# A selective scan on eight cores: one state in four is multiplied by C on GpSimd in place of being transposed

## The edit

In each group of four states, the fourth (states 3, 7, 11 and 15 of a step) is called kept. It gets no DMA transpose. GpSimd multiplies it in place, in `hb`, by C broadcast over the partitions (`times_C`), and TensorE adds the product to `pY_t` with the identity as weights, in two matmuls of 512 columns (`do_y_kept`). Kept states use two buffers of `hb` of their own, the other three states use three of `hb` and three of `hT`. The C of the kept states is made as rows by a matmul at the small projections, stored to DRAM through a corner of `ysb`, and loaded as a broadcast once per window. In GpSimd's list the making of `dt` and `dtu` now comes ahead of the statistics of the second layer norm, and the last builds of the diagonals come after `ysb` times silu(z).

```diff
+NT = 12
+NH = 3
-        CD = sb("CD", [128, NS, NTB, 128], BF16)
+        CD = sb("CD", [128, NT, NTB, 128], BF16)
+        Cbc = sb("Cbc", [128, 4, T], BF16)
-        hb = sb("hb", [128, NH, T], BF16)
+        hb = sb("hb", [128, 5, T], BF16)
...
+        def kept(n):
+            return n % 4 == 3
+        def t_count(g):
+            s, n = divmod(g, NS)
+            return NT * s + 3 * (n // 4) + n % 4
+        def hb_of(g):
+            return (0, 4)[g // 4 % 2] if kept(g % NS) else 1 + g % 4
...
             def turn_h(g):
+                tc = t_count(g)
                 sync.wait_ge(vS, g + 1)
-                if g >= NH:
-                    sync.wait_ge(pY, g - NH + 1)
-                sync.dma_start_transpose(out=hT[g % NH][:], in_=hb[:, g % NH, :]).then_inc(qH[g % NH], 16)
+                if tc >= NH:
+                    sync.wait_ge(pY, tc - NH + 1)
+                sync.dma_start_transpose(out=hT[tc % NH][:], in_=hb[:, hb_of(g), :]).then_inc(qH[tc % NH], 16)
...
+            def do_y_kept(b):
+                tensor.wait_ge(gH, b + 1)
+                for h in range(2):
+                    hs = slice(h * 512, (h + 1) * 512)
+                    ins = tensor.matmul(pYt[:, hs], identb[:], hb[:, hb_of(4 * b + 3), hs], start=False, stop=(b % 4 == 3))
+                ins.then_inc(pYK, 1)
...
-                    if 0 <= 16 * s + n - LAG:
+                    if 0 <= 16 * s + n - LAG and not kept((n - LAG) % NS):
                         do_y(16 * s + n - LAG)
+                    if s >= 0 and n in (8, 13):
+                        do_y_kept(4 * s + (n - 8) // 5)
+                    if s >= 1 and n in (1, 2):
+                        do_y_kept(4 * s - 3 + n)
...
                     if n == 4 and s >= 1:
-                        scalar.wait_ge(pY, 16 * s)
+                        scalar.wait_ge(pY, NT * s)
+                        scalar.wait_ge(pYK, 4 * s)
...
             def scan(g):
-                if g >= NH:
-                    vector.wait_ge(qH[g % NH], 16 * (g // NH))
+                tc = t_count(g)
+                if kept(n) and g >= 8:
+                    vector.wait_ge(pYK, g // 4 - 1)
+                if not kept(n) and tc >= NH:
+                    vector.wait_ge(qH[tc % NH], 16 * (tc // NH))
...
+            def times_C(b):
+                s, k = divmod(b, 4)
+                gpsimd.wait_ge(vS, 4 * b + 4)
+                if s < NSTEP - NJ:
+                    gpsimd.wait_ge(vK, NTB + b + 1)
+                if s % NJ == 0:
+                    gpsimd.wait_ge(qCB, 16 * (4 * (s // NJ) + k + 1))
+                h = hb[:, hb_of(4 * b + 3), :]
+                gpsimd.tensor_tensor(out=h, in0=h, in1=Cbc[:, k, :], op=ALU.mult).then_inc(gH, 1)
...
                     gpsimd.tensor_copy(out=xs[:, 0:3], in_=hist[:, pj, 0:3]).then_inc(gK, 1)
+                if s >= 1:
+                    times_C(4 * s - 1)
...
-                if j == 0 and 1 <= s < NSTEP:
-                    build(w, 14, 20)
...
+                if 0 <= s < NSTEP:
+                    times_C(4 * s)
+                if j == 0 and 1 <= s < NSTEP:
+                    build(w, 14, 20)
                 if turn:
                     build(w + 1, 3, 6)
-                if t2 is not None:
-                    gpsimd.wait_ge(aS2, t2 + 1)
-                    row_stats(st2, gT2)
-                    seq += 1
                 if more:
                     gpsimd.wait_ge(aDT, p + 1)
                     gpsimd.tensor_tensor(out=dt[p % 2][:], in0=dt[p % 2][:], in1=dtu[:], op=ALU.add).then_inc(gDT, 1)
                     gpsimd.wait_ge(gDT, p + 1)
                     gpsimd.tensor_tensor(out=dtu[:], in0=dt[p % 2][:], in1=ut[:], op=ALU.mult).then_inc(gDTU, 1)
+                if 0 <= s < NSTEP:
+                    times_C(4 * s + 1)
+                if t2 is not None:
+                    gpsimd.wait_ge(aS2, t2 + 1)
+                    row_stats(st2, gT2)
+                    seq += 1
...
                 if turn:
                     build(w + 1, 10, 14)
+                if 0 <= s < NSTEP:
+                    times_C(4 * s + 2)
```

More of the change, by code:

```diff
@@ L22 @@
 NB = NG // 4
-NH = 4
+NT = 12
+NH = 3
 LAG = 3
@@ L53, in build_nc @@
     h_xnT = dscr("h_xnT", [128, NK, L], BF16)
+    h_C = dscr("h_C", [NW, 4, T], BF16)
     h_yg = dscr("h_yg", [128, NJ, L], BF16)
@@ L66, in sb @@
             return ent(nc.sbuf_tensor(name, shape, dtype))
-        pX, pY, pXS, pCV, pDT, pLN, pZ, pOU, pT = [sem(n) for n in (
-            "pX", "pY", "pXS", "pCV", "pDT", "pLN", "pZ", "pOU", "pT")]
+        pX, pY, pYK, pXS, pCV, pDT, pLN, pZ, pOU, pT = [sem(n) for n in (
+            "pX", "pY", "pYK", "pXS", "pCV", "pDT", "pLN", "pZ", "pOU", "pT")]
         aC, aE, aXS, aU, aDT, aZ, aYS, aOA, aOB, aST, aRS, aSM, aS2, aR2, aSQ, aV, aFR = [sem(n) for n in (
@@ L74, in build_nc @@
             "vC", "vS", "vK", "vTI", "vXN", "vBD", "vR", "vT2", "vO")]
-        gK, gHU, gDT, gDTU, gYG, gBD, gTI, gXN, gR, gT2, gO, gSEQ, gXB, gFF, gLN, gDD, gCD = [sem(n) for n in (
-            "gK", "gHU", "gDT", "gDTU", "gYG", "gBD", "gTI", "gXN", "gR", "gT2", "gO", "gSEQ", "gXB", "gFF", "gLN", "gDD", "gCD")]
+        gK, gHU, gDT, gDTU, gYG, gBD, gTI, gXN, gR, gT2, gO, gSEQ, gXB, gFF, gLN, gDD, gCD, gH = [sem(n) for n in (
+            "gK", "gHU", "gDT", "gDTU", "gYG", "gBD", "gTI", "gXN", "gR", "gT2", "gO", "gSEQ", "gXB", "gFF", "gLN", "gDD", "gCD", "gH")]
         qC, qCW, qWS, qXW, qXL, qLN, qWx, qWz = [sem(n) for n in (
@@ L82, in build_nc @@
         qXS = [sem("qXSa"), sem("qXSb")]
-        qH = [sem("qHa"), sem("qHb"), sem("qHc"), sem("qHd")]
+        qH = [sem("qHa"), sem("qHb"), sem("qHc")]
         qYS = [sem("qYSa"), sem("qYSb")]
@@ L131, in build_nc @@
         dA = [sb("dA_" + c, [128, T], F32) for c in "abc"]
-        hb = sb("hb", [128, NH, T], BF16)
-        hT = [sb("hT_" + c, [128, NTB, 128], BF16) for c in "abcd"]
+        hb = sb("hb", [128, 5, T], BF16)
+        hT = [sb("hT_" + c, [128, NTB, 128], BF16) for c in "abc"]
         carry = sb("carry", [128, NJ * NS], F32)
         ysb = sb("ysb", [128, T], F32)
+        Cev = ysb[0:4, 0:64].bitcast(BF16)
         ygt = sb("ygt", [128, NJ, 128], BF16)
@@ L180, in later_phase, with carry_of @@
             return ("x", s + 2) if s + 2 < NSTEP else (None, None)
+        def kept(n):
[5 more added lines that the diff above has]
+            return (0, 4)[g // 4 % 2] if kept(g % NS) else 1 + g % 4
+        def carry_of(g):
+            j, n = g // NS % NJ, g % NS
+            return j * NS + n // 4 * 4 + hb_of(g) - n // 4 % 2
         NOQ = (NW - 1) * NJ
@@ L186, in tok, with h_C_of @@
             return slice(i * 128, (i + 1) * 128)
+        def h_C_of(i):
+            return h_C[i // NTB][:, tok(i % NTB)]
         def xin_of(i):
@@ L280, in _, with cbc_load @@
                 sync.dma_start(out=h_xnT[:, :, tok(i)], in_=xnT[:, :, tok(i)]).then_inc(qXS[0], 16)
+                if i >= 1:
+                    sync.wait_ge(aSM, i)
+                    sync.dma_start(out=h_C_of(i - 1), in_=Cev).then_inc(qCS, 16)
+            sync.wait_ge(aSM, NTB)
+            sync.dma_start(out=h_C_of(NTB - 1), in_=Cev).then_inc(qCS, 16)
+            def cbc_load(w, k):
+                sync.wait_ge(qCS, 16 * NTB * (w + 1))
+                if w >= 1:
+                    sync.wait_ge(gH, 4 * (NJ * w - 1) + k + 1)
+                src = h_C[w, k:k + 1, :].to_broadcast([128, T])
+                sync.dma_start(out=Cbc[:, k, :], in_=src).then_inc(qCB, 16)
             def wo_load(l):
@@ L322, in wz_load @@
                     sync.dma_start(out=wz[:], in_=h_Wz[p % NJ].rearrange("p (k c) -> p k c", c=128)).then_inc(qWzl, 16)
+            for k in range(4):
+                cbc_load(0, k)
             for s in range(-1, NSTEP):
@@ L340, in _ @@
                 for n in range(NS):
-                    if s >= 0:
+                    if s >= 0 and not kept(n):
                         turn_h(16 * s + n)
+                    if s >= 0 and j == NJ - 1 and w + 1 < NW and n in (10, 14):
+                        cbc_load(w + 1, (n - 10) // 4)
+                    if s >= 1 and j == 0 and n in (2, 6):
+                        cbc_load(w, 2 + (n - 2) // 4)
                     if q is not None and q % 2 == 0 and n in (13, 15):
@@ L349, in _ @@
                         wo_load((n - 5) // 2)
-                    if q is not None and q % 2 == 0 and n == (7 if j == 0 else 1):
+                    if q is not None and q % 2 == 0 and n == (10 if j == 0 else 1):
                         t = q // 2
@@ L396, in _ @@
                         sync.dma_start(out=xnT[:], in_=h_xnT[:, :, (w + 1) * T:(w + 2) * T]).then_inc(qXW, 16)
-                    if n == 14 and ts is not None:
+                    if n == 13 and ts is not None:
                         sync.wait_ge(aSM, ts + 1)
+                        sync.dma_start(out=h_C_of(ts), in_=Cev).then_inc(qCS, 16)
                         sync.dma_start(out=h_dt[ts // NTB][:, tok(ts % NTB)], in_=dte[:]).then_inc(qDS, 16)
```

(57 more changed lines are left out.)

20 lines of the change are left out of this document (11 added, 9 removed).

## The program it belongs to

```python
xn = _layernorm(x)
x_s, z, B_s, C_s, dt = split(xn @ W_in.T)          # 2048, 2048, 16, 16, 64 columns
x_s = _silu(causal_conv4(x_s) + conv_b)
dt = softplus(dt @ W_dt.T + b_dt)
def step(h, inp):                                  # over the tokens; h is 2048 x 16
    dA = jnp.exp(dt_t[..., None] * A)
    h = dA * h + dt_t[..., None] * b_t[:, None, :] * u_t[..., None]
    y = jnp.einsum('bdn,bn->bd', h, c_t)
    return (h, y)
y = (ys + x_s * D) * _silu(z)
out = _layernorm(xn + y @ W_out.T) * ln_g + ln_b
return x + out + (xn @ CB.T) * (SCB / 127) + bias
```

## Baseline

| | before |
|---|---|
| median of 3 runs | 3189.87 us |
| the profiled execution, its own time | 3186.96 us |
| its span in the trace (slowest core) | 3185.4 us |
| busy: PE, DVE, ACT, POOL | 2287.1 us (72%), 2452.0 us (77%), 2244.6 us (70%), 1313.7 us (41%) |
| the scans on DVE (line 848), one | 2.26 to 2.35 us, 1024 of them |
| packets of the DMA queue that SyncE feeds, as a share of 16 engines' span | 78.1% |
| the queue that GpSimd feeds | 10.5% |
| DMA packets, and those under 512 B | 1380896, 1319072 |
| DMA transposes of states; of all tiles | 1024; 1120 |
| chain of work that ended last | ACT 25%, issue 18%, PE 16%, DMA 15%, DVE 12%, POOL 8%, SPq 5% |

### Its profile

How to read it: one execution, slowest core, us unless ns; L and a number is a source line. 1 busy time by engine, 2 the same in 40 slices (tenths; PEclk the granted TensorE clock), 3 DMA queues, 4 the chain that set the end, 5 groups by cost and what they waited for, 6 DMA issues and landing times.

```text
span 3185.4 us, 64076 instructions; the slowest of 8 cores (3139.9 to 3185.4 us)
## 1 busy us (share of the span) xinstructions
PE 2287.1 (72%) x21376; PEld 1571.9 (49%) x21376; DVE 2452.0 (77%) x1337; ACT 2244.6 (70%) x2594; POOL 1313.7 (41%) x1176
## 2 busy tenths in 40 slices
PE   2666667767577777777757887877757877778768
PEld 1444445545455555555435555555545555555534
DVE  3777777788687888887757888878767878788756
ACT  4666677668577778887657777877757777678732
POOL 0622322222753443434573344444494444443332
PEclk9877888888788999999878899889888899999879
DMA  6689989997999999999959999999868999998894
GB/s 136 110 155 150 154 156 156 143 144 141 174 175 183 175 182 183 183 199 187 191 109 174 203 200 179 193 187 187 187 128 173 185 173 181 172 169 176 167 203 126
DMA packets 1380896, 537.28 MB, mean 169 GB/s; under 512 B 1319072, under 2 KB 1319328, under 8 KB 1380384
## 3 DMA queue, kind: packets, MB, share of 16 engines
q1 hardware_dynamic: 1358080, 457.08, 78.1%
q0 software_dynamic: 22496, 76.10, 10.5%
HBM read 203.55 MB, written 57.41 MB: 82 GB/s over the span
## 4 chain that ended last, share of the span: by engine, by line
ACT 25%; issue 18%; PE 16%; DMA 15%; DVE 12%; POOL 8%; SPq 5%; ACTq 1%; DVEq 0%; POOLq 0%
DVE hb L848 11%; DMA hT_c<-hb 6%; PE pM_t L485 6%; PE pY_t L478 3%; ACT dA_a L729 3%; ACT L729 3%; ACT dA_c L729 3%; ACT dA_b L729 3%; SPq L299 3%; POOL CD L937 3%; ACT L692 2%; DMA hT_d<-hb 2%; ACT L683 2%; DMA hT_b<-hb 2%; DMA hT_a<-hb 2%
## 5 line engine op out<-in xcount | busy, mean ns | idle before, releaser
L848 DVE TENSOR_TENSOR_SCAN hb<-dA_a,carry,pX_b 128x1024 bf16<-128x1024 f32 x128 | 298.6, 2333 | 93.8 <-ACT dA_a L729 71.6
L848 DVE TENSOR_TENSOR_SCAN hb<-dA_c,carry,pX_b 128x1024 bf16<-128x1024 f32 x128 | 298.6, 2333 | 85.1 <-ACT dA_c L729 66.0
L485 PE MATMUL pM_t<-xnT,wx 128*128 128x512 bf16 x1024 | 314.6, 451 | 67.9 <-ACT dtu L767 41.2
L848 DVE TENSOR_TENSOR_SCAN hb<-dA_b,carry,pX_b 128x1024 bf16<-128x1024 f32 x128 | 298.6, 2333 | 77.9 <-ACT dA_b L729 66.0
L848 DVE TENSOR_TENSOR_SCAN hb<-dA_a,carry,pX_a 128x1024 bf16<-128x1024 f32 x128 | 299.1, 2337 | 61.9 <-DMA hT_c<-hb 29.0
L848 DVE TENSOR_TENSOR_SCAN hb<-dA_b,carry,pX_a 128x1024 bf16<-128x1024 f32 x128 | 299.1, 2337 | 59.0 <-DMA hT_c<-hb 25.4
L848 DVE TENSOR_TENSOR_SCAN hb<-dA_c,carry,pX_a 128x1024 bf16<-128x1024 f32 x128 | 299.1, 2337 | 53.7 <-DMA hT_c<-hb 29.0
L485 PE MATMUL pM_t<-xnT,wz 128*128 128x512 bf16 x1024 | 285.4, 416 | 9.8 <-ACT ff L744 9.8
L459 PE MATMUL pX_b<-BD,dtuT_a 128*128 128x128 bf16 x2048 | 169.8, 230 | 136.3 <-DVE hb L848 136.3
L729 ACT ACTIVATE dA_b<-dt_b,A_neg 128x1024 f32<-128x1024 bf16 x171 | 195.9, 1146 | 99.2 <-DVE hb L848 98.8
L459 PE MATMUL pX_b<-BD,dtuT_b 128*128 128x128 bf16 x2048 | 174.2, 234 | 124.0 <-DVE hb L848 124.0
(11 more groups left out here) (198 smaller groups left out, 5834.2 us busy)
## 6 DMA issues: line engine op xcount, KB each, us to landing
ygt<-h_yg SPq DMA_DIRECT2D x28, 512.0 KB, 5.2
xres<-x POOLq DMA_DIRECT2D x28, 512.0 KB, 8.4
wo_a<-h_WoU SPq DMA_DIRECT2D x25, 512.0 KB, 4.8
wo_b<-h_WoU SPq DMA_DIRECT2D x25, 512.0 KB, 4.8
wo_c<-h_WoU SPq DMA_DIRECT2D x25, 512.0 KB, 4.8
wo_d<-h_WoU SPq DMA_DIRECT2D x25, 512.0 KB, 5.0
wo_e<-h_WoU SPq DMA_DIRECT2D x25, 512.0 KB, 4.9
wo_f<-h_WoU SPq DMA_DIRECT2D x25, 512.0 KB, 5.2
```

Source lines behind the costliest of these rows:

```text
L485: ins = tensor.matmul((M0, M1)[h], wt[:, k, :], xnT[:, k, h * 512:(h + 1) * 512], start=(k == 0), stop=(k == NK - 1))
L848: vector.tensor_tensor_scan(out=hb[:, g % NH, :], data0=dA[g % 3][:], data1=pXt[g % 2][:], initial=first, op0=ALU.mult, op1=ALU.add).then_ ...
```

## Forecast, written ahead of the run

It took a ring of VectorE, ScalarE, TensorE and transposes, loosest at the DMA, to set the pace. 100 us of VectorE's waits plus 40 us of late dA, less 40 us for late products, left about 100 us: 3090 us, range 3010 to 3210.

## On the chip

The edit saved 1.1% of the run time.

| | before | after |
|---|---|---|
| median of 4 runs each | 3188.80 us | 3155.88 us |
| ratio to before | | 0.9894 (95%: 0.9856 to 0.9931) |
| the profiled execution; its span | 3186.96; 3185.4 us | 3149.35; 3147.7 us |
| span, median of the eight cores | 3157.0 us | 3127.7 us |

The change makes the kernel faster by 1.1%, about 33 us, a third of the 100 us forecast. First the page of after: span, busy time, DMA queue, and the new products on GpSimd (busy us, mean ns of one, idle before and its releasers).

A forecast was written before the change was run, and what follows sets the result against it.

The forecast's parts named there:

- the sum's credit side: Loop of states: 100 us back from VectorE's waits for transposes, plus some 40 us of dA late behind pY.
- three buffers of transposed states cost nothing: Transposed states' buffers: a buffer is still reused after four states, so three buffers cost nothing.
- The term of 100 us for VectorE's waits: VectorE before scans: half of its 201 us of waits for transposes comes back, 100 us.
- about even: TensorE: trades eight short matmuls for two long ones, at about even cost.
- The term of 40 us for dA that came late behind pY: ScalarE: waited 220.0 us for pY, passing part to scans as late dA; some 40 us comes back.
- The price of 40 us for late products: GpSimd: products come late behind its other waits, most at the changes of window, costing 40 us.
- The rival with the sign turned: TensorE waits 2 us for GpSimd in each of 64 steps, 128 us, some 3280 us; slower by over 1%: 0.20.
- The sentence on dt and dtu: GpSimd's list: making dt and dtu earlier should release SyncE's list sooner; no size given.

## Looking back

### Why the prediction was right or wrong

The direction was right, 3090 us was not: the measured median is 3155.88 us, a gain of 33 us (ratio 0.9894) in place of 100. That lies inside the range of 3010 to 3210 us, but partly by luck, as one piece of the gain stands in no term of the sum. The step that failed is the sum's credit side: 100 us for half of VectorE's waits for transposes, taken as time of the kernel, and 40 us for late dA.

**The main cause of the gain is the DMA's lighter load, worth 39 us.** With 256 transposes of a constant tile added to the changed kernel, and the gain of the second norm read from another row of the same size to make room, it took 3194.8 us, ratio to before 1.0023: 39 us more, as much as the whole gain. But the load is not all of it. In the last of the four windows, which got 36 us shorter, 30 of them stayed with the load back. There the store of `out` and the load of `xres`, 512 KB each, had been issued 1.7 and 2.3 us after the scan of state 14 at the end of every second step, around that state's transpose at 1.9, and state 2 of the next step waited 3.8 us for its buffer; after the change the transpose goes out at 0.13 us, ahead of both, and the wait is 0.4 us, with the load back 0.3 (about 27 us less in a core). No term of the prediction has that. Against the two stand the late products, 18 to 26 us, and a prologue that is 5 us longer. Each of these was measured by itself; that they add up to the 33 us is not shown.

GpSimd's products took 2.13 us each, 544 us in all, as forecast, and that three buffers of transposed states cost nothing was not contradicted: a buffer still comes round after four states.

In what follows a place is one of the 16 turns of TensorE's list in a step: at place n it makes the pX of state n + 1, adds an earlier state to pY, and does a share of the projections.

**The term of 100 us for VectorE's waits was right as a wait and wrong as a gain.** The prediction took half of VectorE's 201 us of waits for transposes as time of the kernel. In the median of the eight cores these waits fell from 180 to 82 us, by 98 (38 of them before state 2, most where the transpose of every second step meets the bulk transfers). But the waits of the same scans for TensorE's pX rose from 99 to 175 us, by 76. A scan starts when the last of its inputs is there; with the transpose out of the way the next was TensorE, which now puts two identity matmuls for a kept state into places of its list that also hold projections. Without the identity matmuls the waits for pX went back to 97 us, though 42 us of direct waits for the product came in their place on the slowest core. That TensorE was "about even" was true of its busy time (2287 and 2272 us) and beside the point. Some 30 us of the 76 belong to the window changes: without GpSimd's products the waits for pX fell to 145 us. With one of the pairs moved to an emptier place they stayed at 172 us, so that place alone does not have the others. How the rest divides between the pairs stayed open.

**The term of 40 us for dA that came late behind pY did not exist.** The prediction read ScalarE's 220 us of waits for pY as a consequence of late transposes. The runs point to TensorE's order: the last states of a step are added at place 2 of the next step's list, behind a pX that waits for a scan. The change left that place as it was, so ScalarE's wait stayed (232 us) and the waits for dA too (268 and 255 us in the median core). With the identity matmuls of states 11 and 15 left out, so that pY closes one place earlier, the kernel took 3045.6 us, 0.9517 of before, and the waits for dA fell to 157 us; leaving out the other two pairs as well changed nothing that the intervals can tell (3024.5 us, 0.9523). This is the largest hold that the runs found on the changed kernel, 110 to 131 us, and the change did not touch it; the kernel before has the same wait behind it (before state 5, 1.04 and 1.92 us in even and odd steps of the middle windows, 1.41 and 2.16 after), but was not run without its matmuls there. Whether the late closing itself or the work at these two places holds, no run took apart.

**The price of 40 us for late products was too high, and in the right place.** Without the products the kernel took 3130.0 us, 26 us less by the medians and 18 by the ratios, with 44 us less in the three window changes and 16 more elsewhere; most at the changes of window, the prediction had said. The rival with the sign turned, TensorE waiting for GpSimd in each of 64 steps, did not happen; it waited 8 times, 56 us in all.

**The sentence on dt and dtu was right as a mechanism, and missed a side effect of about 28 us.** It said that making them earlier would release SyncE's list sooner. That happened: in the even steps of the middle windows GpSimd has dtu ready 10.1 us ahead of the end of state 14's scan (5.9 in the kernel before, 6.1 in the changed kernel with the old order), and state 12's transpose, behind that of dtu in SyncE's list, goes out 0.13 us after its scan (1.82 before, 0.40 with the old order; medians). But in the changed kernel the same reordering also lets GpSimd reach the end of its step earlier against the scans, so that in the middle windows the store of `out` and the load of `xres` start 0.4 and 1.0 us after the scan of state 14, around its transpose at 0.7 us; with the old order they start at 2.75 and 3.3 us, in the kernel before, without the products, at 0.85 and 1.4. That transpose then lands late (8.3 us in the median, against 4.3 with the old order), and state 2 of the next step waits for its buffer, 2.10 us in each odd step. With these two transfers issued about 1.5 us later and the new order kept, the kernel took 3121.8 us, 0.9805 of before; with the old order it took 3122 us in two runs. The reordering did not bring the meeting about: the kernel before had it too (2.98 us in these steps), and in the changed kernel with the old order it was gone (0.00). The middle windows, which gained nothing from 256 transposes fewer (625 and 622 us against 627 and 621), took 607 us each with the transfers later.

The traces show in what sizes the two meet: SyncE's queue moved 394.17 MB in 1090304 packets, 362 bytes each, GpSimd's 76.10 MB in 22496, 3.4 KB each. The Trainium skill, page "DMA: Bandwidth & Descriptors", section "Queues, rings and completion order", says that a DMA engine takes turns between the queues that have work, a whole packet at a time. By that rule a transpose that meets a bulk transfer gives up turns to it, and moves the less in its own the smaller its packets are; the scan that still stood for a transpose 11 us after its issue, where 3.5 us to landing is the median, agrees with it. No run here shows the turns themselves, nor that what the trace counts as a packet is what the page calls one.

The prediction also missed that the prologue grew: the first scan starts 5 us later.

### What to carry to other kernels

A wait that goes away is worth only the distance to the next input of the same instruction: before a saved wait is booked as time, look at what else the waiting instruction needs and when that is ready. When a wait lasts on an engine that works a fixed list, ask first at which place of that list its releaser stands; if the place is late, no faster supplier helps. And when an engine that also issues bulk transfers gets a new order or new work, check what small, urgent transfer is in flight at the moment at which they will now start. Last, a load that is put back and takes the sum of a gain away has not shown where the gain was: compare it stretch by stretch.

### What the runs showed of the hardware

A shift of under 2 us in the start of two 512 KB transfers moved the whole kernel by 0.9%, as a scan stood for over 11 us after the issue of its transpose, 3.5 us to landing in the median, when that was issued between them. In the middle windows the transpose in that place took 8.3 us to land in the median, and 4.3 us when the transfers were issued 2 us behind it. GpSimd's 256 added multiplications, 544 us, did not slow the scans on VectorE: 2333 to 2337 ns before, 2333 to 2336 after.
